# A graph network step on one core: a share of the histogram on ScalarE, stores paced by gathers, and dense units spread anew

**Trace summary.** The page is one execution under the profiler, slowest core; times in us unless marked ns, Lnnn a source line. Parts: engine busy times, 40 slices in busy tenths (PEclk is TensorE's granted clock), DMA queues, the critical chain, the costliest instruction groups (busy, mean ns, idle before and its releaser), DMA issues. The chain is left out here.

```text
span 3840.6 us, 59364 instructions
## 1 busy us (share of the span) xinstructions
PE 3128.3 (81%) x15098; PEld 2233.3 (58%) x15249; DVE 3252.1 (85%) x8099; ACT 2253.9 (59%) x5539; POOL 2750.8 (72%) x2757
## 2 busy tenths in 40 slices
PE   5669929999979888888888888889899998766663
PEld 3432214444447777767777677777777777644552
DVE  7889927777769999989999899999899999998883
ACT  2210018888867666666666666667666666444452
POOL 7777746777757777677777577776576666777776
PEclk8779959999989999999999999999999999888787
DMA  7973497888856666656666566666555555333331
GB/s 95 124 87 54 59 109 228 238 244 235 243 160 160 157 153 153 149 138 153 155 150 152 137 151 155 154 151 160 132 136 133 134 133 131 106 113 118 110 107 57
DMA packets 714045, 548.80 MB, mean 143 GB/s; under 512 B 434422, under 2 KB 590673, under 8 KB 713711
## 3 DMA queue, kind: packets, MB, share of 16 engines
q1 hardware_dynamic: 625903, 444.35, 47.5%
q0 software_dynamic: 87808, 100.64, 13.8%
HBM read 328.56 MB, written 218.81 MB: 143 GB/s over the span
## 5 line engine op out<-in xcount | busy, mean ns | idle before, releaser
L592 POOL DMA_INDIRECT early<-table,src_row x1176 | 1177.8, 1001 | 500.5 <-issue 370.7
L802 PE MATMUL psum<-gate_w,early 128*128 128x256 f32 x3136 | 743.1, 380 | 0.0
L819 PE MATMUL psum<-dense,gate_pair 128*128 128x256 f32 x1960 | 531.5, 395 | 169.6 <-ACT dense L965 169.6
L802 PEld LDWEIGHTS psum<-gate_w,early 128*128 128x128 f32 x3136 | 599.0, 191 | 118.1 <-issue 1.6
L819 PEld LDWEIGHTS psum<-dense,gate_pair 128*128 128x128 f32 x1960 | 366.4, 194 | 257.8 <-ACT dense L965 210.1
L592 POOL DMA_INDIRECT early<-edge_rows,edge_idx x392 | 377.5, 963 | 184.7 <-issue 160.9
L1356 DVE TENSOR_TENSOR_SCAN early<-early,psum 64x512 f32<-64x512 f32 x392 | 496.0, 1265 | 14.2 <-PE psum L789 12.5
L659 POOL DMA_INDIRECT out_dram<-msgb,rep_idx x392 | 413.6, 1055 | 128.9 <-issue 128.2
L592 POOL DMA_INDIRECT early<-xm,src_node x392 | 387.2, 988 | 149.7 <-issue 119.2
L592 POOL DMA_INDIRECT msgb<-x_dram,early x392 | 390.3, 996 | 119.4 <-issue 119.0
L826 PE MATMUL psum<-dense,gate_pair 128*128 128x256 f32 x980 | 336.1, 426 | 157.3 <-DVE dense L1399 155.3
(11 more groups left out here) (198 smaller groups left out, 6879.0 us busy)
## 6 DMA issues: line engine op xcount, KB each, us to landing
dense<-table SPq DMA_DIRECT2D x487, 128.0 KB
early<-run_mask SPq DMA_DIRECT2D x196, 256.0 KB
table<-early SPq DMA_DIRECT2D x147, 256.0 KB
early<-table SPq DMA_DIRECT2D x147, 256.0 KB
table<-dense SPq DMA_DIRECT2D x146, 256.0 KB, 3.8
table<-dense SPq DMA_DIRECT2D x292, 128.0 KB
xm<-dense SPq DMA_DIRECT2D x98, 260.0 KB, 3.9
early<-slot_x SPq DMA_DIRECT2D x98, 256.0 KB, 3.0
```

Source lines behind the costliest of these rows:

```text
L592: pool.indirect_dma_start(out=o, out_offset=None, in_=rows, in_offset=bass.IndirectOffsetOnAxis(ap=idx, axis=0)).then_inc(s, 16)
L802: mm = nc.tensor.matmul(slot_gates[k % 2][:, u, :], X[k % 2][:, u * P:(u + 1) * P], gate_w[:, :], start=False, stop=(u == 3), skip_group_c ...
L819: mm = nc.tensor.matmul(bank[5][:, g * BW:(g + 1) * BW], gate_pair[:, g * P:(g + 1) * P], hTb[m % 3], start=True, stop=True)
```

**Timings so far.**

| what | value |
|---|---|
| time before, median of 3 runs | 3824.64 us (3819.73 to 3829.75) |
| the profiled execution | 3842.32 us, its span 3840.6 us |
| busy: PE, DVE, ACT, POOL | 81%, 85%, 59%, 72% of the span |
| mean granted TensorE clock | 0.943 |

**Reference program.**

```python
i, j = src, dst
msg_base = relu(edge_attr @ W1.T + b1) @ W2.T + b2
h = x
for _ in range(4):
    msg = msg_base * h[j]
    agg = segment_sum(msg, i, num_segments=N)
    h = gru_cell(agg, h, W_ih, b_ih, W_hh, b_hh)
out = layernorm(x + h)
```

**Modification.** It does five things. ScalarE makes 98 of the 392 histogram tiles, 9 of them ahead of the edge network and 89 behind it: it squares the difference of the high part and takes 1 minus that through a Relu, and takes the sign of the difference of the low part with 785 half-shifted columns, so that each count is half the difference of two neighbouring sums; DVE's 294 tiles are made to match (`is_lt`, times 2). The columns for it are split ahead of the sort. The edge network's passes move into the turns of the sort. The x[target] stores: 40 ahead of the units up front, the other 9 spread over their ticks 2 to 24. The units up front become 157 (three fifths of step 2), the ones behind 78 + 196 + 196; the row groups come at ticks 30, 32, 35 and so on instead of 12, 14, 17. And from the first unit of step 4 (tick 274) until the slots end (tick 416) a unit is worked off in two of three ticks, so that 101 units instead of 74 follow the last slot tick.

```diff
+LO1 = LO + 1
-ROW_AT = 12
-ROW_STEP = 43
-XI_BEFORE = GROUPS
+ROW_AT = 30
+ROW_STEP = 42
+XI_BEFORE = 40
+XI_AT = 2
+XI_STEP = 44
...
+MLP_FIRST = 5
+MLP_TURNS = (0, 2, 0, 2, 0, 2, 1, 2, 1, 2, 1, 2, 2, 3, 0, 5, 0, 5, 0, 6, 0, 5, 0, 0)
+HIST_EARLY = 9
+HIST_DVE = (TILES - HIST_EARLY) * 10 // 13
+HIST_ACT = TILES - HIST_DVE
...
 def a_units():
-    units = [(1, 0), (1, 1), (1, 2), (2, 0)]
-    for j in range(4, A_TILES + 2, 2):
-        units += [(1, i) for i in (j - 1, j) if i < A_TILES] + [(2, j - 2)]
-    return units
+    units, at, due, j = [], {}, [], 0
+    while j < A_TILES or due:
+        late = due and len(units) - at[due[0]] >= 3
+        if late and (units[-1][0] == 1 or len(units) - at[due[0]] >= 4 or j == A_TILES):
+            units.append((2, due.pop(0)))
+        elif j < A_TILES:
+            at[j] = len(units)
+            units.append((1, j))
+            if j % 5 not in (1, 3):
+                due.append(j)
+            j += 1
+        else:
+            units.append((2, due.pop(0)))
+    return units
 def dense_units():
-    units = [(2, j) for j in range(B_TILES) if j // 2 % 2 == 1]
+    units = [(2, j) for j in range(B_TILES) if j // 2 % 5 in (1, 3)]
...
+        UNIT_AT = [tick for tick in range(len(TICK)) if tick < NB or tick % 3 != 2]
+        UNIT_AT += range(len(TICK), len(TICK) + ND - len(UNIT_AT))
+        UNIT = {tick: m for m, tick in enumerate(UNIT_AT)}
...
-        DENSE_TICKS = ND + 12
+        DENSE_TICKS = UNIT_AT[-1] + 13
...
-                if xi_at < GROUPS:
+                if xi_at < GROUPS and n >= XI_AT + XI_STEP * (xi_at - XI_BEFORE) // 16:
                     store_xi(xi_at)
                     xi_at += 1
...
+            for d in range(HIST_DVE):
+                count_dve(d)
+                if counted - HIST_EARLY < (d + 1) * (HIST_ACT - HIST_EARLY) // HIST_DVE:
+                    count_act(counted)
+                    counted += 1
...
+                if units_to(UNIT_AT[m] - 5) > 0:
+                    pe.wait_ge(S["b_rows"], units_to(UNIT_AT[m] - 5))
...
+            def signs(a):
+                if a >= 3:
+                    act.wait_ge(S["signs_used"], a - 2)
+                nc.scalar.activation(act_sq[a % 2], iota_hi, ACT.Square, bias=hi_f[:, a:a + 1], scale=-1.0).then_inc(S["hi_squared"], 1)
+                nc.scalar.activation(act_lo[a % 3], iota_lo, ACT.Sign, bias=lo_f[:, a:a + 1], scale=-1.0)
+                act.wait_ge(S["hi_squared"], a + 1)
+                nc.scalar.activation(act_hi[a % 3], act_sq[a % 2], ACT.Relu, bias=ones_f[:, 0:1], scale=-1.0).then_inc(S["signs_ready"], 1)
...
-            for c in range(TILES):
-                if c >= NOL:
-                    dve.wait_ge(S["ones_used"], c - NOL + 1)
-                TS(one_hi[c % 4], iota_hi, hi_f[:, c:c + 1], None, ALU.is_equal)
-                TS(one_lo[c % NOL], iota_lo, lo_f[:, c:c + 1], None, ALU.is_equal).then_inc(S["ones_ready"], 1)
+            for d in range(HIST_DVE):
+                c = HIST_ACT + d
+                if d >= NOL:
+                    dve.wait_ge(S["ones_used"], d - NOL + 1)
+                TS(one_hi[d % 4], iota_hi, hi_f[:, c:c + 1], None, ALU.is_equal)
+                TS(one_lo[d % NOL], iota_lo, lo_f[:, c:c + 1], 2.0, ALU.is_lt, ALU.mult).then_inc(S["ones_ready"], 1)
...
-                if tick < ND:
-                    gates_b(tick)
-                if 3 <= tick < ND + 3:
-                    back_b(tick - 3)
+                if unit_at(tick) is not None:
+                    gates_b(unit_at(tick))
+                if unit_at(tick - 3) is not None:
+                    back_b(unit_at(tick - 3))
```

More of the change, by code:

```diff
@@ L153, in carve @@
                 assert at[0] <= size, (at[0], size)
-                return a if dt == F32 else a.bitcast(dt)
+                return a if dt == F32 else a.bitcast(dt)[:, 0:cols]
             return carve, at
@@ L198, in gnn_program @@
         map_f = carve(LO)
[L199 to L202, removed]
         one_hi = [carve(P, BF16) for b in range(4)]
-        one_lo = [carve(LO, BF16) for b in range(NOL)]
+        one_lo = [carve(LO1, BF16) for b in range(NOL)]
         assert at[0] <= sort_end, (at[0], sort_end)
@@ L228, in gnn_program @@
         over = at[0]
+        at[0] = 3 * GW
+        iota_lo = carve(LO1, F16)
+        iota_hi = carve(P, F16)
+        hi_f = carve(TILES)
+        lo_f = carve(TILES)
+        sum_f = carve(LO1)
+        assert at[0] <= over, (at[0], over)
+        at[0] = over
         R = [carve(GW) for b in range(2)]
@@ L234, in gnn_program @@
         cnt_f = carve(LO)
-        acc_f = carve(LO)
+        acc_f = carve(LO1)
         node_f = carve(LO)
+        act_lo = [carve(LO1, BF16) for b in range(3)]
+        act_hi = [carve(P, BF16) for b in range(3)]
+        act_sq = [carve(P, BF16) for b in range(2)]
+        map_end = at[0]
+        at[0] -= 3 * ((LO1 + 1) // 2) + 3 * HID + P
         pos_i = carve(LO, I32)
         pos_a = carve(LO, I32)
+        at[0] = max(at[0], map_end)
         s8 = carve(A_TILES)
@@ L273, in gnn_program @@
             "hid_summed", "hid_ready", "base_summed", "base_copied", "base_stored0", "base_stored1", "base_stored2",
+            "cnt_loaded", "iota_ready", "columns_split", "hi_squared", "signs_ready", "signs_used",
             "ones_ready", "ones_used", "split_step", "counted", "s8_ready", "prefixed", "map_step", "map_set",
@@ L291, in gnn_program @@
         block = ctx.enter_context(nc.Block())
-        W_DMAS = 6 + 3 + 2 + 3 + 10 + 6
+        W_DMAS = 6 + 3 + 1 + 3 + 10 + 6
         def uses(n, nb):
@@ L312, in turn_list @@
                 if L != lay:
-                    res.append((kk[k], 0 if m >= 15 else (len(ls) + 1) // 4 if len(ls) > 3 else 0))
+                    res.append(kk[k])
                     k ^= 1
                     if m >= 15:
-                        res.append((pp[p], (len(ls) + 1) // 2))
+                        res.append(pp[p])
                         p ^= 1
@@ L323, in turn_list @@
                     k ^= 1
-            return res + [(kk[k], 0), (pp[p], 0)]
+            return res + [kk[k], pp[p]]
         TURNS = turn_list()
-        MLP_FIRST = 5
-        MLP_SORT = MLP_FIRST + sum(w for _, w in TURNS)
-        MLP_TILES = (TILES - 16) // (GROUPS + 1 - MLP_SORT)
+        assert len(TURNS) == len(MLP_TURNS)
+        LO_HALVES = ((0, LO // 2), (LO // 2, LO1 - LO // 2))
         ROW_TICK = {ROW_AT + ROW_STEP * g // 16: g for g in range(GROUPS)}
@@ L344, in gnn_program, with unit_at, units_to, norm_group_at @@
         AT = {k: tick for tick, k in enumerate(TICK) if k is not None}
+        UNIT_AT = [tick for tick in range(len(TICK)) if tick < NB or tick % 3 != 2]
+        UNIT_AT += range(len(TICK), len(TICK) + ND - len(UNIT_AT))
+        UNIT = {tick: m for m, tick in enumerate(UNIT_AT)}
+        def unit_at(tick):
+            return UNIT.get(tick)
+        def units_to(tick):
+            return sum(1 for at in UNIT_AT if at <= tick)
+        def norm_group_at(tick):
+            m = UNIT.get(tick)
+            return (m - NB) // 4 if m is not None and m >= NB and (m - NB) % 4 == 3 else None
         def slot_at(tick):
             return TICK[tick] if 0 <= tick < len(TICK) else None
-        DENSE_TICKS = ND + 12
+        DENSE_TICKS = UNIT_AT[-1] + 13
         TICKS = max(len(TICK) + 4, DENSE_TICKS, NORM_AT + 3 * PAIRS + 1)
@@ L372, in _ @@
             sp.dma_start(src_get_i, src_get).then_inc(S["cols_loaded"], 16)
+            sp.dma_start(src_cnt_i, src_cnt).then_inc(S["cnt_loaded"], 16)
             sp.wait_ge(S["zeros_set"], 1)
@@ L391, in _ @@
                 sp.dma_start(dst_i, dst_cols).then_inc(w, 16)
-                sp.dma_start(src_cnt_i, src_cnt).then_inc(w, 16)
                 sp.dma_start(gate_w[0:HID, 0:2 * HID], wit[:, 0:2 * HID]).then_inc(w, 16)
@@ L537, in _ @@
             load_mask(0)
-            for m in range(3):
-                load_dense(m)
+            for tick in range(3):
+                load_dense(unit_at(tick))
             for tick in range(TICKS):
@@ L547, in _ @@
                     load_mask(k // 2 + 1)
[L548 to L554, removed]
+                m = unit_at(tick + 3)
+                if m is not None:
+                    load_dense(m)
+                m = unit_at(tick - 4)
+                if m is not None and m < NB:
+                    store_dense(m)
+                q = norm_group_at(tick - 9)
+                if q is not None:
                     if q >= 1:
@@ L579, in _ @@
             iota(block_e, [[BLOCK_E, BLOCKS], [0, P]], 0, 0, "iotas_set", allow_small_or_imprecise_dtypes=True)
-            iota(acc_f, [[1, LO]], 0, 0, "iotas_set", allow_small_or_imprecise_dtypes=True)
+            iota(acc_f, [[1, LO1]], 0, 0, "iotas_set", allow_small_or_imprecise_dtypes=True)
             iota(node_f, [[GT * P, A_TILES], [1, GT]], 0, GT, "iotas_set", allow_small_or_imprecise_dtypes=True)
@@ L685, in mlp, with count_act, count_dve @@
                     mm.then_inc(S["base_summed"], 1)
```

(166 more changed lines are left out.)

**Forecast.** The prediction took GpSimd's back-to-back issue of gathers and scatters as the bound; 24 + 30 + 60 = 114 us won, less 10 us for late waits, gave 3720 us, with 8 in 10 between 3665 and 3790.

**Outcome.** Change in run time: +0.61%.

| what | before | after |
|---|---|---|
| time, ratio after : before | | 1.0061, 95% interval 1.0048 to 1.0074 |
| the profiled execution, its span | 3842.32 us, 3840.6 us | 3854.59 us, 3852.9 us |
| last state gather issued | 3291.2 us | 3204.7 us |
| closing scatters, first to last issue | 3292.5 to 3833.7 us | 3206.1 to 3845.9 us |
| last dense unit on VectorE | 3780.5 us | 3794.7 us |

Ratios and times here are of undisturbed executions (median of the changed kernel 3854.59 us, of the kernel before 3832.83 us over 15); in 4 of the changed kernel's 15, and in others of kernels with its front, everything came 110 to 140 us later.

A forecast was written before the change was run, and what follows sets the result against it.

The forecast's parts named there:

- the term for the tail: Closing scatters: 20 to 27 more dense units use up VectorE's slack at the end; 10 us charged for waits near the last groups.
- 114 us won: Whole kernel: 24 us from earlier row gathers, 30 from the xm wait and 60 from the wait for VectorE's messages.
- The sentence on how the change could end slower: Closing scatters: at 6.5 us per tail unit, 20 more make the tail 130 us longer, about 3840 us; slower had chance 0.08.
- GpSimd's issue sets the pace: Where the change acts: GpSimd issues 2,352 gathers and scatters back to back, idle almost only in the gap between two issues.
- TensorE began step 1: Front: 98 fewer histogram tiles on VectorE are 66 us, so step 1 can begin about 66 us earlier.
- GpSimd's gap before the row gathers: Behind the x[target] gathers: a 44.1 us wait for their stores; row gathers were to begin about 24 us earlier.
- The wait of 31 us for the last `xm` store: Front: GpSimd's 30.6 us wait should go, as the earlier start covers some 37 us for ten more units up front.
- The wait for VectorE's messages: Late in the span: of GpSimd's 70.4 us wait, about 60 go with units in two of three ticks.
- The tile times: Histogram: each tile costs VectorE 427 + 244 ns.

**Why the prediction was wrong.**

The change was forecast to take 3720 us, 2.7% less; it is 0.6% slower.

**Main cause.** Working step 4's dense units in two of three ticks leaves 107 of them after the first closing scatter, where 83 were left before. They need 589 us there, where 83 needed 488. Since each pair of scatter groups must follow the dense rows that it overwrites, GpSimd waits 100.2 us for rows, and the 392 scatters last 639.8 us in place of 541.2: the 86 us that had been won by then are spent, and 12 us more. Put into the old kernel alone, the skipped ticks cost 2.1% (3905 us against 3825). With them taken out of the changed kernel, the rest of the change takes 0.9991 of the old time, where the whole took 1.0061. With one tick in six skipped in place of one in three, and VectorE's histogram broken up by small copies, the kernel takes 0.9892 of it.

**The step that failed** is the term for the tail. The forecast had 20 to 27 more units "eat the slack that VectorE had at the end" and charged 10 us for it; the scatters became 98.6 us longer. The slack was never worked out, and there was hardly any. In the old trace the last unit starts its step on VectorE at 3780.5 us and the last scatter is issued at 3833.7, 53 us later; but most of that is needed. Where the scatters wait, the last wait ends 0.6 to 0.7 us after the last unit's step (so in the four traces that have such a wait), and 40 scatters are then still to be issued, 51 us. Here is the 40th scatter from the end, in the old kernel and in the changed one:

```profile
3783.19 0.98 POOL L659 DMA_INDIRECT out_dram<-msgb,rep_idx  x1 [0.31 <-issue]
```

```profile
3795.37 1.03 POOL L710 DMA_INDIRECT out_dram<-msgb,rep_idx  x1 [8.73 <-SPq L609]
```

In the old kernel it came 2.6 us after the last unit, so about 2 us were free. The 24 more units took 588.6 - 488.0 = 100.6 us, 4.2 us each; less those 2 us that is the 98.6 us. Of the 117 us by which the sum went wrong (114 us won and 10 us lost, for 86 and 99), this term is 89.

The sentence on how the change could end slower had the path right (the tail outgrows the scatters) and came to 3840 us, near the 3855 measured; what was wrong was to take it for unlikely. That it came so near is in part luck: it took 6.5 us for a unit that cost 4.2, and 20 units for 24, on top of a gain of 114 us that was 86.

**What was right.** GpSimd's issue sets the pace through the gathers, and less waiting there brought the closing scatters forward. (The 2,352 instructions of the forecast are the gathers alone; with the 392 scatters they are 2,744.) TensorE began step 1 at 438 us in place of 497, 59 us earlier (66 forecast). GpSimd's gap before the row gathers fell from 44.1 to 26.1 us, and these gathers began 14 us earlier (24 forecast). The wait of 31 us for the last `xm` store went, so that the `xm` gathers began 45 us earlier (54 forecast). The wait for VectorE's messages fell by 38 us (60 forecast). Up to the first scatter that is 86 us of 114. The tile times held: 430 and 242 ns on VectorE.

**The front is worth less in time than in the traces.** With a unit in every tick, the changed front gains 0.1%, within its interval (0.9975 to 1.0006), although its first scatter stood 33 us ahead of the old kernel's trace. The profiled execution of the old kernel was a long one (3842 us, median 3833), and in the run of the old kernel with the skipped ticks alone, which has the old front, the `xm` gathers began at 1090 us, not at 1108, so that about 27 of the 45 us may be the front's. Some 14 us went again on longer waits for slot states (72.9 us, before 59.3). These shares are inferred from single traces, not isolated; which of its parts (ScalarE's tiles, the stores, the 157 units) earns it was not tried.

**Not the cause.** TensorE's granted clock fell to 0.95 (mean of 3000 to 3200 us) in the thinned ticks, where it had been 1.00; with extra matmuls on TensorE there it was 0.98, and the kernel took 3868 to 3872 us, no less.

**What to carry to other kernels.**

When work is moved out of a shared stage into a tail that overlaps another stream, count what is left at the moment that the stream starts, multiply it by the pace of the tail read from the trace, and set the sum against the length of the stream up to the last item that must wait for the tail. Here that was some 490 us, 541 less the last 40 scatters: 83 units took 488 us of it, 107 took 589. The slack is a number, not a feeling. Work that is put off returns later at the cost of its chain: 3.95 us a unit when only units were left, while no engine was busy for more than three quarters of the time (from 3700 to 3790 us TensorE 67 and VectorE 60 of 90 us). Of the three shares tried, the best was the one where both streams end together: with one unit in six left out, 85 units took 494 us and no scatter waited, and the kernel (with the small copies in it) was faster than with none and with one in three left out.

**What the runs showed of the hardware that was not expected.**

An unbroken row of VectorE operations can hold up a GpSimd gather for as long as it lasts. In the changed kernel with a unit left out in every sixth tick, busy us of the engines (TensorE, its weight loads, VectorE, ScalarE, GpSimd), granted clock, DMA share and GB/s during the histogram:

```profile
300.00:350.00 50.00, 50.00 (x264) 20.22 (x264) 50.00 (x203) 46.39 (x94) 50.00 (x1) 1.00 0.26 23
350.00:400.00 50.00, 50.00 (x265) 20.27 (x263) 50.00 (x203) 45.49 (x93) 50.00 (x1) 1.00 0.00 1
```

GpSimd sits in one instruction, the DMAs move 1 GB/s, and VectorE issues its 16-bit tensor-scalar operations with no gap. In the timeline the gather's end falls on the end of VectorE's last histogram tile:

```profile
287.91 141.71 POOL L643 DMA_INDIRECT msgb<-x_dram,early  x1 [0.30 <-issue]
429.92 0.94 POOL L643 DMA_INDIRECT msgb<-x_dram,early  x1 [0.30 <-issue]
```

```profile
429.08 0.41 DVE L1310 TENSOR_SCALAR early<-dense 128x785 bf16<-128x785 f16 x1
429.46 0.17 DVE L1322 MEMSET center_pair<- 128x128 f32 x1
```

The trace of the kernel with its scatters sent elsewhere shows the same: a gather of 141.5 us that ends at 410.3 us, with VectorE's last histogram tile at 410.1. With a copy of 16 columns out of PSUM after every fourth tile (0.16 us each) the longest of these gathers took 1.8 us, and the kernel 3798 us in place of 3910. Six executions of it lay within 17 us; that the copies always prevent the block is not shown, and the run without them was on another chip. The block is not certain to happen: the changed kernel's own trace has VectorE busy for 96.00 of 96 us from 288 to 384 us as well, and 73 gathers were issued there; in that trace each took about 1.22 us around 300 us, a little more than usual.

The Trainium skill, on its page "SBUF — State Buffer", section "SBUF: two separate sides", says that GpSimd cannot write the descriptors of its DMAs while VectorE runs an operation in a two-port mode, and that the port is held for the whole instruction. The trace agrees in kind, with a block of 141.7 us over some 280 pairs of operations; that VectorE's operations ran in such a mode no run here shows, and that gathers do slip between such operations in another trace of the same histogram is more than the sentence says.
